# Side work moved to other slots of a chain of pivots, and idle matmuls behind the chain

### What is the reference?

```python
# rotation: N=288, D=64
U, _ = jnp.linalg.qr(P)                      # P is 288 x 64
v = silu(cond) @ W.T + b                     # 2016 angles
R = expm(A)                                  # A skew, from v
z = einsum('btn,nd->btd', x, U); z_rot = einsum('btd,bde->bte', z, R)
x = x + einsum('btd,nd->btn', z_rot - z, U)
# block: H=288, NH=16, HD=18, MLP=1152
mod = swish(c) @ w_mod + b_mod
sh_msa, sc_msa, g_msa, sh_mlp, sc_mlp, g_mlp = split(mod, 6)
xn = _ln(x) * (1 + sc_msa) + sh_msa
q, k, v = split(xn @ w_qkv + b_qkv)          # then q = _ln(q, g_q), k = _ln(k, g_k)
o = softmax(q k^T * HD ** -0.5) v
x = x + g_msa * (o @ w_proj + b_proj)
xn2 = _ln(x) * (1 + sc_mlp) + sh_mlp
x = x + g_mlp * (gelu(xn2 @ w1 + b1) @ w2 + b2)
```

### What was edited?

Slots and counts of gap units are changed; some operations move within the order of their engine. The first modulation matmuls move from the head of the first block to behind `rep_z(1)`. The queue of short work may overlap its two halves of coordinates, since they use banks 5 and 6 now. ScalarE's rounding of w1 begins in slot 41 and not 33, w_proj's moves from slot 41 to 50, and w2's from slots 48, 49, 52 to 57, 60, 66. GpSimd's `low_w` (low halves of the modulated weights) stands ahead of the folding of the angles. The units of the queue in the gaps and between the rounds of the exponential are spread otherwise, 120 in place of 118 up to the chain's end. Idle matmuls of 128 columns are put in front of three waits behind the chain, and two are added at its end.

```diff
-WEIGHT_SLOTS = (33, 34, 35, 36, 37, 39, 41, 48, 49, 52)
-EXPM_SLOTS = (46, 47, 50, 55, 56, 57, 60, 65, 66, 70, 75, 76)
+WEIGHT_SLOTS = (41, 43, 46, 47, 48, 49, 50, 57, 60, 66)
+EXPM_SLOTS = (45, 47, 50, 55, 56, 57, 60, 65, 66, 68, 75, 77)
-GAPS = ((0, 0, 0, 0, 0, 0), (0, 1, 1, 3, 1, 1), (0, 1, 1, 3, 1, 1), (3, 1, 1, 3, 1, 1), (0, 2, 2, 2, 2, 2)) + ((0, 2, 2, 3, 2, 2),) * 3
+GAPS = ((0, 0, 0, 0, 0, 0),
+        (0, 0, 1, 3, 0, 3),
+        (0, 1, 2, 3, 0, 1),
+        (2, 1, 1, 4, 1, 1),
+        (0, 2, 4, 3, 4, 2),
+        (0, 2, 2, 6, 2, 1),
+        (0, 2, 2, 5, 3, 2),
+        (0, 3, 2, 4, 0, 2))
-ROUND_GAPS = (3, 5, 7, 12)
-BASIS_IDLE, COORDINATES_IDLE = 6, 12
+ROUND_GAPS = (3, 3, 4, 14)
+BASIS_IDLE, COORDINATES_IDLE = 8, 12
+MEANS_IDLE, SCORE_IDLE, VALUE_IDLE = 2, 3, 3
+MOD_AT, SUMS_AT = 15, 14
-A0_SLOTS = (56, 58, 61, 65, 67, 69, 72, 75, 76, 78)
+A0_SLOTS = (55, 57, 59, 64, 66, 68, 72, 76, 81, 82)
@@ GpSimd
             inverse_rows(1)
+            low_w()
             pool.wait_ge(fold_loaded, 16)
...
-            low_w()
             inverse_rows(2)
...
             inverse_rows(3)
+            pool.wait_ge(pth_ready, 3)
+            add_low(pt_l[0:D, :], Pt_two[0:D, :], ptl_ready)
+            inverse_rows(4)
             pool.wait_ge(xl_ready, 32)
...
+            inverse_rows(5)
             pool.wait_ge(rows_loaded, ROW_LOADS)
...
             low_w1()
             low_wp()
-
-            pool.wait_ge(pth_ready, 3)
-            add_low(pt_l[0:D, :], Pt_two[0:D, :], ptl_ready)
-            inverse_rows(4)
-            for m in range(2):
+            for m in range(3):
                 low_w2(m)
-            inverse_rows(5)
-            low_w2(2)
             inverse_rows(6)
@@ ScalarE, slots
-                copy(z0T[:, 512 * i:512 * i + 512], ps[0:D, 5, :], z0_kept)
+                copy(z0T[:, 512 * i:512 * i + 512], ps[0:D, 5 + i, :], z0_kept)
...
-                elif slot == 8:
-                    keep_mod()
                 elif 10 <= slot < 16:
                     high_x((slot - 10) // 2, slot % 2)
+                    if slot == MOD_AT:
+                        keep_mod()
...
-                elif slot == 38:
+                elif slot == 36:
                     keep_cb()
...
                 elif slot == 44:
                     keep_low()
+                    keep_z0(1)
                 elif slot == 45:
-                    keep_z0(1)
                     keep_means()
                     keep_skew()
-                elif slot == 47:
+                elif slot == 48:
                     keep_pw(0)
                     scale_pt()
-                elif slot == 54:
+                elif slot == 56:
                     keep_pw(1)
+                elif slot == 67:
+                    keep_pw(2)
                 elif slot == 69:
-                    keep_pw(2)
-                elif slot == 70:
                     high_pw()
@@ TensorE
-                to = ps[0:D, 5, :]
+                to = ps[0:D, 5 + i, :]
...
-                            wait(pe, z0_kept, i)
+                            wait(pe, cb_kept, i)
...
-                    pe.wait_ge(cb_kept, 1)
+                    pe.wait_ge(z0_kept, 2)
...
                 if b == 0:
                     basis_means()
-                    modulation(7, MOD_BLOCKS, cols_psum)
...
                     rep_z(b + 1)
+                    if b == 0:
+                        modulation(7, MOD_BLOCKS, cols_psum)
...
             fill(3)
+            pe.wait_ge(zl_ready, 3)
+            keep_clock(MEANS_IDLE, 0)
...
             qk_unit(FIRST + 1)
+            keep_clock(SCORE_IDLE, 3)
...
                 scores(n)
+                if n == PV_LAG:
+                    pe.wait_ge(v_ready, 1)
+                    keep_clock(VALUE_IDLE, 5)
@@ VectorE, slots
-                elif slot in (11, 12, 13):
-                    weight_sum(slot - 11)
-                elif slot == 16:
+                elif SUMS_AT <= slot < SUMS_AT + 3:
+                    weight_sum(slot - SUMS_AT)
+                elif slot == 17:
                     modulation_columns()
```

More of the change, by code:

```diff
@@ L1291, in short_parts @@
                     yield from angles(part)
-                for i in range(2):
-                    yield from coordinates(i)
+                yield from coordinates(0)
+                yield from coordinates(1)
                 yield from basis_weights(0)
```

### What does the profiler show before the change?

How to read it: one execution, slowest core, us unless ns; L and a number is a source line. 1 busy time by engine, 2 the same in 40 slices (tenths; PEclk the granted TensorE clock), 3 DMA queues, 4 the chain that set the end, 5 groups by cost and what they waited for, 6 DMA issues and landing times.

```text
span 226.8 us, 4543 instructions; the slowest of 8 cores (222.4 to 226.8 us)
## 1 busy us (share of the span) xinstructions
PE 177.7 (78%) x1377; PEld 100.7 (44%) x1377; DVE 152.4 (67%) x799; ACT 130.9 (58%) x362; POOL 67.7 (30%) x159
## 2 busy tenths in 40 slices
PE   1527247778952999979989899969989999868990
PEld 0413123434420354455655657725334334757870
DVE  0684279869866775586879739999887522786811
ACT  2721646599699729952437224883768889105400
POOL 2770057200057803230011103234444562060000
PEclk9999999999995555555587999999999999999986
DMA  2999999985996889903003000000000000000001
GB/s 30 211 255 290 219 218 229 190 60 113 244 271 74 28 52 119 107 5 39 4 1 20 0 3 0 1 0 3 0 3 0 4 4 6 0 0 3 0 29 31
DMA packets 8840, 16.26 MB, mean 72 GB/s; under 512 B 2080, under 2 KB 6603, under 8 KB 8524
## 3 DMA queue, kind: packets, MB, share of 16 engines
q1 hardware_dynamic: 7308, 13.19, 29.3%
q0 software_dynamic: 1504, 2.73, 10.3%
HBM read 12.14 MB, written 0.29 MB: 55 GB/s over the span
## 4 chain that ended last, share of the span: by engine, by line
PE 34%; SPq 23%; DVE 15%; ACT 10%; issue 9%; DMA 4%; POOL 2%; POOLq 0%; ACTq 0%; DVEq 0%
SPq L392 10%; PE ps L1210 5%; SPq L374 5%; PE ps L1452 4%; DMA a_mod<-in_w 4%; PE ps L1596 4%; PE ps L1588 3%; SPq L401 3%; SPq L376 2%; PE ps L1438 2%; ACT a_prob L1012 2%; PE ps L1256 2%; PE ps L1134 1%; PE ps L1187 1%; PE ps L1426 1%
## 5 line engine op out<-in xcount | busy, mean ns | idle before, releaser
L1012 ACT ACTIVATE a_prob<-ps 128x1024 f32<-128x1024 f32 x32 | 31.4, 1027 | 10.2 <-PE ps L1438 10.2
L1452 PE MATMUL ps<-a_prob,a_x 128*32 128x256 f32 x256 | 20.2, 391 | 1.0 <-POOL a_x L649 0.8
L1210 PE MATMUL ps<-a_wh,a_x 128*128 128x288 f16 x72 | 20.9, 354 | 0.0
L722 ACT ACTIVATE r_rows<-z_blk,inv_root 64x9 f32<-64x9 f32 (+3 forms) x64 | 18.1, 286 | 0.0
L715 ACT ACTIVATE inv_root<-z_rcp 64x1 f32<-64x1 f32 x64 | 12.5, 195 | 9.8 <-DVE z_rcp L1639 9.2
L726 ACT ACTIVATE a<-ps 128x288 f32<-128x288 f32 (+7 forms) x28 | 10.4, 387 | 8.5 <-PE ps L1213 5.7
L1658 DVE SCALAR_TENSOR_TENSOR z_blk<-z_prod,z_rcp,z_blk 64x63 f32<-64x63 f32 (+6 forms) x56 | 13.8, 246 | 0.9
L1438 PE MATMUL ps<-a_mod 64*128 64x256 f16 x128 | 13.7, 273 | 0.8 <-DVE a_mod L1951 0.6
L1711 DVE SCALAR_TENSOR_TENSOR m_blk<-m_prod,m_rcp,m_blk 64x64 f32<-64x64 f32 (+6 forms) x56 | 13.5, 241 | 0.4
L1668 DVE SCALAR_TENSOR_TENSOR m_pos<-m_blk 64x9 f32<-64x9 f32 (+7 forms) x63 | 10.0, 158 | 4.2 <-ACT m_blk L710 3.1
L1210 PE MATMUL ps<-a_wh,a_prob 128*128 128x288 f16 x36 | 12.7, 353 | 0.0
(11 more groups left out here) (336 smaller groups left out, 469.3 us busy)
## 6 DMA issues: line engine op xcount, KB each, us to landing
a_prob<-in_W_fold SPq DMA_DIRECT2D x1, 2304.0 KB, 25.9
a_mod<-in_w_mod SPq DMA_DIRECT2D x1, 1944.0 KB, 11.7
a_prob<-in_w SPq DMA_DIRECT2D x1, 1296.0 KB, 7.8
a_x<-in_x_own SPq DMA_DIRECT2D x1, 1152.0 KB, 36.5
a_mod<-in_w SPq DMA_DIRECT2D x1, 1152.0 KB, 16.0
a_x<-in_x_t SPq DMA_DIRECT2D x1, 1024.0 KB, 13.6
a_w<-in_w_qkv SPq DMA_DIRECT2D x1, 864.0 KB
a_w<-a_prob POOLq DMA_DIRECT2D x3, 216.0 KB, 5.1
```

Source lines behind the costliest of these rows:

```text
L722: act.activation(r_rows[:, b % 2, k, k:BLK + 1], z_blk[:, b % Z_SLOTS, k, k:BLK + 1], ACT.Copy, scale=inv_root[:, s:s + 1]).then_inc(r_row ...
L1012: act.activation(prob[:, n % SLOTS, :], ps[:, slot:slot + 2, :].rearrange("p a q -> p (a q)"), ACT.Exp, scale=HD ** -0.5).then_inc(exp_don ...
L1210: pe.matmul(to, xs[:, c, tokens], w[:, c, cols], start=(pas == 0), stop=False)
L1452: mm = pe.matmul(ps[32 * h:32 * h + 32, 4 + u // 2, OWN * (u % 2):OWN * (u % 2) + OWN], v_op[:, t, HG * u + h, :], prob[:, n % SLOTS, at:a ...
```

### How long did it take before?

| what | value |
|---|---|
| measured times | 228.53 us median (226.14 to 228.59) |
| profiled execution, its own time | 228.63 us |
| its span, slowest core (core 4) | 226.8 us |
| spans of the 8 cores | 222.4 to 226.8 us |
| busy: PE, DVE, ACT, POOL | 78%, 67%, 58%, 30% |
| first matmul behind the chain of pivots starts (L1358) | 129.54 us |
| granted TensorE clock, slices from about 68 to 113 us | 0.5 |
| longest waits of ACT on loads: w1 (L870 on `in_w`) | 2.2 us, until 62.68 us |
| L1065 (`rep_z`) of the fifth block starts (timeline); a w1 pass of ACT (L726, 128 x 1152) | 69.72 us; 1.15 us |
| wait of PE for the first half of the coordinates' copy (L1134 on `z0T`) | 3.5 us |

### What happened to the run time?

Change in run time: -3.1%.

The changed kernel takes 220.58 us (median of 4 runs, 220.32 to 220.82), the kernel before 227.84 us (4 runs, 226.14 to 228.59): a ratio of 0.9693, with a 95% interval of 0.9646 to 0.9741. It is 7.3 us faster, where 4.8 us were forecast; 220.58 us lies inside the stated range. The profiled execution took 220.32 us, its slowest core (core 5) 218.6 us.

What follows compares the result with a forecast made beforehand. The chain of pivots, held up in turn by loads, ScalarE and TensorE, was taken as the place of the gain. Terms 1.1 + 1 + 2.5 - 0.5 + 1 - 0.3 = 4.8 us gave 223.7 us, between 218.5 and 228.5.

Steps and rivals of the forecast that it cites:

- The early part: Chain up to the third block's trip: modulation sent later, that trip waiting for folded weights at about 41.6, 1.1 us gained.
- the extra microsecond: ScalarE, busy all 12 us from 48 to 60, begins that stretch with more done: 1 us added.
- The fourth block: ScalarE no longer waits for w1 or rounds it ahead of the coordinates' copy: 14.2 to about 11.5 us, 2.5 us gained.
- The fifth to eighth block: Later chain, judged by 84 to 96 us: TensorE busy 11.54 us at half clock, so the lead is kept but hardly grows.
- the weights' copies: Later chain on ScalarE: w1 and w_proj replace w2, and w2 loads the later slots, minus 0.5 us.
- the fills: Units of queue work moved between the chain's gaps: plus 1 us.
- The strongest case against: ScalarE's work in slots 41 to 50 makes TensorE's trips and exponential rounds wait, giving back all 4.8 us: 229 us.
- The full clock: Opposite surprise: TensorE keeps its full clock longer, for some 218 us.
- Behind the chain: After the chain's end: only some idle matmuls are added, minus 0.3 us.

### Why was the prediction right, and where its steps missed?

**The main cause.** ScalarE's rounding of w1, w_proj and w2 was moved to later slots of the pivot chain, and it pays only because GpSimd issues the low halves of the modulated weights ahead of the folding of the angles. With the slots put back in the changed kernel, which leaves the early issue in place, the time was 226.5 us in place of 220.6. With the new slots alone in the kernel before it was 230.8 us, slower than its 227.0, because TensorE then stood 8.5 us (4.0 to 9.2 us on the eight cores) for the low halves. With both it was 224.7 us against 228.0, 3.3 us of the 7.3. The other 4 us are in the rest of the change. Of its parts that were put back one by one, the counts of queue units in the gaps are the largest: with the old counts the chain ended 3.1 us later and the kernel took 222.3 us, 1.8 us more, which is not clear of noise. The separate banks for the two halves of the coordinates, the remaining moves on GpSimd and those of ScalarE's copies were not put back by themselves, so their share stays open.

**The direction and the range were right.** 223.7 us was forecast with 218.5 to 228.5 us, and 220.58 us measured, a gain of 7.3 us where 4.8 were summed up. The terms missed in both directions, so the sum is closer than its parts.

**The early part: the size near at one trip, for another reason, and worthless at the end.** With the modulation sent later, the forecast gave 1.1 us for the trip to the third block, which was to wait for the folded weights, and 1 us for what ScalarE has done ahead. That trip came 1.4 us earlier (38.9 and not 40.3 us), but only two of eight cores waited for the folded weights, 0.26 us. TensorE stood 4.8 us in front of it for VectorE's copy of the pivot rows. That copy had been as late as the weights in the kernel before (it began at 40.91 us on core 4, where the weights were in at 40.93 us), and it began 1.6 us earlier on core 5 (37.58 and not 39.21 us). So that 1.1 us came near is luck. VectorE was busy 11.22 of the 12 us from 26 to 38 us on core 5, and three of its short operations took 1.13 to 1.17 us, each beside an operation of GpSimd that ended with it. ScalarE then was busy for the whole next block in either kernel (12.90 and 13.00 us on core 5) and the lead was 1.1 us a block later: the extra microsecond missed. With the modulation and its slots put back, the kernel took 219.8 us and the chain ended only 0.5 us later.

**The fourth block: right, a little small.** The forecast was 2.5 us for not waiting for w1 and not rounding it ahead of the coordinates' copy. From trip to trip the block fell from 14.5 to 11.3 us, 3.2 us. The coordinates' copy started at 65.2 and not at 71.4 us on core 5. TensorE's wait of 3.5 us for that copy, which the forecast counted here, stood behind the trip to the fifth block (68 to 72 us on core 5), so its gain belongs to the next step.

**The fifth to eighth block: the step that failed.** It was said that TensorE is busy 11.54 of the 12 us from 84 to 96 us, so the lead "is kept but hardly grows", with -0.5 us for the weights' copies and +1 us for the fills. The stretch fell from 60.4 us (67.7 to 128.1) to 57.5 us (63.5 to 121.0), 2.9 us where 0.5 were forecast. The 11.54 us, from core 4, had been read as a full engine for all of these blocks. On core 5 the same window of the kernel before has TensorE busy 10.57 us and ScalarE 11.74 us:

```profile
84.00:96.00 12.00, 10.57 (x47) 5.09 (x45) 6.82 (x48) 11.74 (x31) 3.58 (x8) 0.50 0.85 100
```

The waits of the kernel before show what held the chain there (core 5, timelines of TensorE and of VectorE):

```profile
72.10 0.61 PE L1134 MATMUL ps<-a_x,p_h 128*64 128x512 f16 x1 [3.51 <-ACT z0T L726]
...
96.46 0.68 PE L1256 MATMUL ps<-a_expm,scaled_i 64*64 64x128 f32 x2 [1.42 <-ACT a_expm L726]
```

```profile
88.66 0.22 DVE L1648 TENSOR_TENSOR z_prod<-z_blk 64x63 f32<-64x63 f32 x1 [1.29 <-ACT z_blk L701]
...
94.85 0.16 DVE L1668 SCALAR_TENSOR_TENSOR m_pos<-m_blk 64x9 f32<-64x9 f32 x1 [1.76 <-ACT m_blk L710]
...
102.02 0.34 DVE L1722 COPY z_rows<-ps 8x192 f32<-8x192 f32 x1 [1.87 <-PE ps L1080]
```

TensorE waited 3.5 us for the coordinates' copy and 1.4 us for a round of the matrix exponential, both of ScalarE. VectorE waited for ScalarE's copies of the z block and the m block and for a trip. Its three waits stood in the sixth block (86.3 to 103.6 us), where ScalarE rounded w2 three times; after the change VectorE's longest wait there is 0.7 us, and the block takes 14.3 and not 17.3 us. TensorE's busy time in the fifth block says the same: 14.67 of 18.2 us before, 15.87 of 16.3 us after. The price put on w1 and w_proj in slots 41 to 50 did not show, though they are more than was counted: w1 has eight passes of about 1.15 us and not six.

**The strongest case against pointed at the right place and the wrong engine.** It was said that the kernel would end at 229 us if ScalarE's new work in slots 41 to 50 held up TensorE's trips. The new slots alone did end at 230.8 us, but for the low halves that GpSimd had not issued. The sum had no term for the order of GpSimd's instructions, which was worth 6 us in the presence of the new slots (230.8 to 224.7).

**The full clock was not the lever it was taken for.** The forecast's surprise to the good side was a TensorE that keeps its full clock longer, for 218 us. Four cores of the changed kernel are granted 1.00 all through the chain, where every core was granted 0.50 from 72 to 108 us before. But core 5 with 1.00 and core 2 with 0.50 run the same matmuls at the same pace: their chains end at 121.1 and 120.6 us. So a granted 1.00 in this stretch gave nothing back; what a faster pace there would give, no run shows. The last section has the rows.

**Behind the chain** idle matmuls were priced at 0.3 us, and nothing of that size can be told from noise (220.57 us without them, 220.58 us with them). The last stretch, from the last exponential to the end, grew from 33.8 to 35.4 us, which no step had. It took 33.6 to 34.2 us on the four cores of one die and 35.8 to 36.1 us on the other die, where the granted clock was 0.87 to 0.88 from 190 to 206 us and 0.81 from 206 to 214 us. In the kernel before three cores had 0.79 to 0.89 in a window of this stretch (35.0 to 35.9 us), and the others, with 1.00, took 32.4 to 34.4 us.

### What carries over to other kernels?

Side work that stands in a slot ahead of its data holds up the chain twice, by the wait and by its own length; put it behind the landing of its load, and then ask what each engine that is now early will need next. A part that is a loss alone can carry most of a gain: here the slots need the reordering on another engine, so look for the producer of every operand of the stage that moves forward. A full engine in one window doesn't show that a stage is bound by it: take the stage's stretches from trip to trip and list the waits in each.

### What did the hardware show that was not expected?

**The granted clock and the pace of the matmuls.** Two cores of the changed kernel in the same run, timeline of TensorE, fp16 matmuls of 512 columns one behind another. Core 2:

```profile
64.03 0.63 PE L1141 MATMUL ps<-a_x,p_h 128*64 128x512 f16 x1
64.46 0.63 PE L1141 MATMUL ps<-a_x,p_l 128*64 128x512 f16 x1
64.89 0.63 PE L1141 MATMUL ps<-a_prob,p_h 128*64 128x512 f16 x1
```

Core 5:

```profile
64.75 0.63 PE L1141 MATMUL ps<-a_x,p_h 128*64 128x512 f16 x1
65.17 0.63 PE L1141 MATMUL ps<-a_x,p_l 128*64 128x512 f16 x1
65.60 0.63 PE L1141 MATMUL ps<-a_prob,p_h 128*64 128x512 f16 x1
```

Both start one every 0.43 us. The window from 84 to 96 us, core 2 and then core 5:

```profile
84.00:96.00 12.00, 11.91 (x61) 7.26 (x60) 10.49 (x75) 8.38 (x29) 6.23 (x12) 0.50 0.28 34
```

```profile
84.00:96.00 12.00, 11.91 (x61) 7.07 (x60) 10.35 (x72) 8.35 (x32) 5.54 (x12) 1.00 0.22 27
```

The granted clock is 0.50 on one and 1.00 on the other, and the matmuls of 288 columns start 0.24 us apart on both. The Trainium skill states in "TensorE: Matmul & The Clock Gate", section "Wait — 56ns, not 53.3ns?", that starts are exactly N / 1.2 GHz apart while the array is at its lower level; 512 columns in 0.43 us and 288 in 0.24 us agree, so both cores ran at the 1.2 GHz level, whatever the record says. The same page warns in "Seeing it yourself" that recorded clock events of this gate have been seen to be unreliable; core 5's 1.00 is such a case. On both cores the distance falls to 0.12 us at about 117 us, which is the 2.4 GHz level; ahead of that TensorE had run these matmuls almost back to back. So in this chain the pace is to be read from the starts.

**A third level at the end.** From 206 to 214 us the granted clock was 0.81 on core 5 and 1.00 on core 2, and here the pace follows it: the 54 matmuls of the last product took 6.78 us on core 2 (timeline of TensorE),

```profile
204.35 6.78 PE L1610 MATMUL ps<-a_w,a_prob 128*128 128x288 f16 x54
```

and 8.15 us on core 5:

```profile
205.91 8.15 PE L1610 MATMUL ps<-a_w,a_prob 128*128 128x288 f16 x54
```

and the window of core 5:

```profile
206.00:214.00 8.00, 8.00 (x55) 5.68 (x53) 2.06 (x6) 0.48 (x1) 0.00 (x0) 0.81 0.07 21
```

The same page, in "Seeing it yourself", tells of a limit of peak current at 13/16 of the clock once three cores of a die run dense matmuls; 0.81 is 13/16, and in this run it fell on all four cores of one die, while the other had 0.99 to 1.00 in that window. In the kernel before two cores of a die ran their last product at that pace (37 of its matmuls in 5.64 us on core 4) and core 6 of the same die did not (37 in 4.70 us). What makes one core or die meet it and another not was not tried.
